# Two spectral layers on eight cores: the last row transform, the order of the work behind x's last load, and which operand of layer 1 moves

## The diff under test

The last pair's row transform is two halves, issued ahead of the column transform of the pair before; the order of TensorE's and ScalarE's work behind it changes, and the spectra of the last pair get a bank of PSUM of their own. On VectorE the second unit of weights is turned behind the moments and not ahead of them. The inverse's input from layer 0 is made in parts of 3, 4 and 1 blocks. Layer 1 is 24 products with 24 (32 read) columns of the scaled input stationary and 192 columns of the weights moving, in three banks; each bank is turned by a 32x32 transpose on VectorE and picked out by a copy on ScalarE.

```diff
-        taken = [m0, m1]
+        taken = [m0, m1, t1]
-        o1p = m1
+        o1p = [m1[:, :], t1[:, :], pa[:, 0:512]]
...
-                    sp.wait_ge(s_l1, 1)
+                    sp.wait_ge(s_l1, 3)
                 else:
-                    sp.wait_ge(s_o1t, 1)
+                    sp.wait_ge(s_o1t, 3)
...
+            def last_row_transform(s, half):
+                if half == 0:
+                    pe.wait_ge(s_rows, s - 1)
+                    pe.wait_ge(*loaded(2 * s))
+                pe.wait_ge(*loaded(2 * s + 1, half=half))
+                for j in (2 * half, 2 * half + 1):
...
-            def layer1():
-                pe.wait_ge(s_w1, 4 * 16)
-                pe.wait_ge(s_prod, 2)
-                for yq in range(3):
-                    for m in range(K1):
-                        for j in range(4):
-                            kx = 4 * yq + j
-                            last = nc.tensor.matmul(o1p[32 * j:32 * j + 32, 48 * yq + 4 * m:48 * yq + 4 * m + 4],
-                                                    w1_of(0, P, [[K1 * K1, C]], K1 * m + kx),
-                                                    const[:, 48 * kx + 4 * m:48 * kx + 4 * m + 4],
-                                                    start=True, stop=True)
+            def layer1(yq):
+                for half in range(2):
+                    for j in range(4):
+                        kx, col = 4 * yq + j, 192 * half
+                        last = nc.tensor.matmul(o1p[yq][32 * j:32 * j + 32, col:col + 192],
+                                                const[:, 48 * kx + 24 * half:48 * kx + 24 * half + 32],
+                                                w1_of(0, P, [[K1, 6], [K1 * K1, C]], 6 * K1 * half + kx),
+                                                start=(half == 0), stop=True, skip_group_check=True)
...
             turn_rows(NP - 2)
+            last_row_transform(NP - 1, 0)
+            last_row_transform(NP - 1, 1)
             col_transform(NP - 2)
-            last_row_transform(NP - 1)
+            turn_rows(NP - 1)
             take(1, (0,))
-            turn_rows(NP - 1)
+            col_transform(NP - 1)
             take(1, (1,))
-            col_transform(NP - 1)
+            moments()
             take(2)
-            moments()
             own_spectra()
-            own_input1()
...
                 if g == 0:
+                    own_input1()
                     own_energy()
...
+            inverse_input0(0)
             added_spectra(6, 8)
-            inverse_input0(range(0, 4))
+            added_input1(0)
             totals(1)
-            inverse_input0(range(4, 6))
-            added_input1()
-            inverse_input0(range(6, 8))
-            layer1()
-            inverse_input1()
+            added_input1(1)
+            inverse_input0(1)
+            inverse_input0(2)
...
             copy_cols(s - 1)
+            copy_rows(s)
             copy_halves(s - 1)
-            copy_rows(s)
-            copy_spectra(1)
             copy_cols(s)
             copy_halves(s)
+            copy_spectra(1)
             copy_spectra(2)
...
+            for yq in range(3):
+                act.wait_ge(s_o1w, yq + 1)
+                tile, at = o1w[yq]
+                copy(o1[:, 48 * yq:48 * yq + 48], view(tile, at, [[192, 2], [36, 6], [1, 4]])).then_inc(s_o1, 1)
...
             wide_squares()
-            turn_w0(0)
-            turn_w0(1)
+            turn_w0(0, (0,))
             wide_means()
+            turn_w0(0, (1,))
             variance()
             spectra_by_channel()
+            turn_w0(1)
...
-            dve.wait_ge(s_l1, 1)
-            nc.vector.tensor_copy(o1[:, :], o1p[:, 0:144]).then_inc(s_o1, 1)
-            dve.wait_ge(s_o1t, 1)
+            for yq in range(3):
+                dve.wait_ge(s_l1, yq + 1)
+                tile, at = o1w[yq]
+                nc.vector.transpose(tile[:, at:at + 384], o1p[yq][:, 0:384]).then_inc(s_o1w, 1)
+            dve.wait_ge(s_o1t, 3)
```

More of the change, by code:

```diff
@@ L246, in two_layers @@
         proj_in = ym[:, 0:C]
+        o1w = [(turn, 0), (turn, 512), (ym, 0)]
         sq_wide, dc_wide = ym[:, 0:P], ym[:, P:2 * P]
@@ L267, in two_layers @@
         ft, zb = pb[:, 0:512], pb[:, 512:1024]
-        taken = [m0, m1]
+        taken = [m0, m1, t1]
         ymix = [pb[:, 0:512], pb[:, 512:1024], m1[:, :], pa[:, 512:1024]]
-        inv0 = [pa[:, 0:512], pb[:, 0:512]]
+        inv0 = [(0, pa, 0, 3), (3, pb, 0, 4), (7, pb, 512, 1)]
         sx = m0
         lin = t1
-        o1p = m1
-        o1t = pa
+        o1p = [m1[:, :], t1[:, :], pa[:, 0:512]]
         g_rows = [pb[:, 0:512], pb[:, 512:1024]]
@@ L356, in two_layers @@
         s_l1 = sem("s_l1")
+        s_o1w = sem("s_o1w")
         s_o1 = sem("s_o1")
@@ L473, in row_transform @@
                     last.then_inc(s_fa, 1)
[L475 to L483, removed]
+            def last_row_transform(s, half):
[4 more added lines that the diff above has]
+                for j in (2 * half, 2 * half + 1):
+                    for i in range(2):
+                        last = row_part(s, i, j)
+                if half:
+                    last.then_inc(s_fa, 1)
             def turn_rows(s):
@@ L515, in take @@
                 p0, n = TAKES[g], TAKES[g + 1] - TAKES[g]
-                bank, at = taken[p0 // HALF], K0 * p0
-                col = 2 * K0 * (p0 % HALF)
+                bank, at = taken[g], K0 * p0
                 if 0 in parts:
                     pe.wait_ge(s_z, p0 + n)
-                    if g == 2:
-                        pe.wait_ge(s_spec, 2)
                     for i in range(2):
-                        dst = view(bank, col + K0 * i, [[2 * K0, n], [1, K0]])
+                        dst = view(bank, K0 * i, [[2 * K0, n], [1, K0]])
                         nc.tensor.matmul(dst, con(f"take_c{i}"), zall[:, at:at + K0 * n],
-                                         start=(p0 % HALF == 0 and i == 0), stop=False, skip_group_check=True)
+                                         start=(i == 0), stop=False, skip_group_check=True)
                 if 1 in parts:
                     for i in range(2):
-                        dst = view(bank, col + K0 * i, [[2 * K0, n], [1, K0]])
+                        dst = view(bank, K0 * i, [[2 * K0, n], [1, K0]])
                         at_sin = NP * K0 + at
@@ L531, in take @@
                                          stop=False, skip_group_check=True)
-                    nc.tensor.matmul(view(bank, col, [[2 * K0, n], [K0, 2]]), con("center"),
+                    nc.tensor.matmul(view(bank, 0, [[2 * K0, n], [K0, 2]]), con("center"),
                                      view(zall, at, [[K0, n], [0, 2]]), start=False, stop=True,
@@ L595, in added_spectra, with added_input1 @@
                                      start=False, stop=True, skip_group_check=True).then_inc(s_sx, 1)
[L597 to L604, removed]
-            def inverse_input0(part):
-                for k in part:
-                    last = nc.tensor.matmul(inv0[k // 4][0:64, P * (k % 4):P * (k % 4) + P], ym[:, 64 * k:64 * k + 64],
-                                            proj_bd[:, :], start=True, stop=True)
+            def added_input1(part):
+                if part == 0:
+                    pe.wait_ge(s_low1, 1)
+                    nc.tensor.matmul(lin[:, 0:K1 * C], con("add1", 0, P, 64), csb[0:64, 0:K1 * C], start=False,
+                                     stop=False, skip_group_check=True)
+                else:
+                    nc.tensor.matmul(lin[:, 0:C], con("add1_first", 0, P, 64), csb[0:64, 0:C], start=False, stop=False,
+                                     skip_group_check=True)
+                    nc.tensor.matmul(lin[:, 0:C], con("add1_swap", 0, P, 64), view(csb, 1, [[2, NP], [-1, 2]], 64),
+                                     start=False, stop=True, skip_group_check=True).then_inc(s_yl, 1)
+            def inverse_input0(part):
+                k0, bank, at, n = inv0[part]
+                for k in range(n):
+                    last = nc.tensor.matmul(bank[0:64, at + P * k:at + P * k + P],
+                                            ym[:, 64 * (k0 + k):64 * (k0 + k) + 64], proj_bd[:, :], start=True,
+                                            stop=True)
                 last.then_inc(s_cst, 1)
@@ L618, in totals, with inverse_input1 @@
                     last.then_inc(s_tot, 1)
-            def layer1():
-                pe.wait_ge(s_w1, 4 * 16)
-                pe.wait_ge(s_prod, 2)
-                for yq in range(3):
-                    for m in range(K1):
-                        for j in range(4):
-                            kx = 4 * yq + j
-                            last = nc.tensor.matmul(o1p[32 * j:32 * j + 32, 48 * yq + 4 * m:48 * yq + 4 * m + 4],
-                                                    w1_of(0, P, [[K1 * K1, C]], K1 * m + kx),
-                                                    const[:, 48 * kx + 4 * m:48 * kx + 4 * m + 4],
```

(48 more changed lines are left out.)

## What the kernel has to compute

```python
# layer 0, layer 1: x = x + conv(group_norm(x))
x_ft = rfftn(x)                                            # layer 0: 32 x 32 modes kept
out_modes = einsum('bcij,oijc->boij', x_ft[:, :, :32, :32], Wc)   # Wc = proj . (coeff_real + i coeff_imag)
x = x + irfftn(out_modes, padded)
x_ft = rfft2(x)                                            # layer 1: 12 x 12 low and 12 x 12 high modes
lo = einsum('bixy,ioxy->boxy', x_ft[:, :, :12, :12], w1)
hi = einsum('bixy,ioxy->boxy', x_ft[:, :, -12:, :12], w2)
x = x + irfft2(lo and hi, padded)
```

## Where the time went without the edit

| what | value |
|---|---|
| time, median of 3 (lowest to highest) | 308.38 us (307.43 to 310.88) |
| the profiled execution: its time, the span of its slowest core | 311.67 us, 309.6 us |
| busy share of the span: PE, DVE, ACT, POOL | 77%, 55%, 32%, 6% |
| DMA: read, written, mean over the span | 59.76 MB, 33.55 MB, 301 GB/s |
| last product of the squares of x ends (DVE L870) | 111.8 us |
| first loads of the second part of the weight ring issued (SPq L393) | 131.93 us |
| rows of the inverse start (PE L649) | 177.50 us |
| first add on DVE (L989) | 184.29 us |

### Its profile

The page is one execution under the profiler, slowest core; times in us unless marked ns, Lnnn a source line. Parts: engine busy times, 40 slices in busy tenths (PEclk is TensorE's granted clock), DMA queues, the critical chain, the costliest instruction groups (busy, mean ns, idle before and its releaser), DMA issues.

```text
span 309.6 us, 4277 instructions; the slowest of 8 cores (301.0 to 309.6 us)
## 1 busy us (share of the span) xinstructions
PE 237.1 (77%) x1620; PEld 128.4 (41%) x1620; DVE 171.4 (55%) x270; ACT 99.7 (32%) x207; POOL 19.5 (6%) x43
## 2 busy tenths in 40 slices
PE   0459988888999893975794499999999999995000
PEld 0113443334543453853474345554555545543000
DVE  0314334433453654846610159999999999998000
ACT  1234666555675522584411012112121121210000
POOL 0000000000000000688000000000000000000000
PEclk9989999999999997585555579999999999999555
DMA  6999999999999999679997299999999999999992
GB/s 162 310 339 358 330 344 338 341 339 349 346 327 326 314 253 249 166 169 237 229 237 322 91 379 225 312 313 313 341 363 399 351 349 356 346 344 355 352 394 123
DMA packets 13892, 93.59 MB, mean 302 GB/s; under 512 B 1968, under 2 KB 2096, under 8 KB 3248
## 3 DMA queue, kind: packets, MB, share of 16 engines
q1 hardware_dynamic: 8976, 59.77, 61.6%
q10 hardware_dynamic: 4896, 33.56, 32.0%
HBM read 59.76 MB, written 33.55 MB: 301 GB/s over the span
## 4 chain that ended last, share of the span: by engine, by line
DMA 24%; issue 19%; DVE 18%; PE 16%; SPq 14%; ACT 1%; DVEq 0%; ACTq 0%
DVE xres L989 15%; DMA xres<-in_x_dram 11%; SPq L411 11%; DMA xres<-n_L_conv_coeff_imag_dram 9%; PE pa L460 4%; DMA xres<-n_L_conv_coeff_real_dram 3%; SPq L393 2%; PE m L627 2%; PE pb L649 1%; DVE xres L922 1%; PE m L546 1%; DVE gs L981 1%; PE pb L500 1%; PE pb L572 1%; PE pa L608 1%
## 5 line engine op out<-in xcount | busy, mean ns | idle before, releaser
L460 PE MATMUL pa<-xres,const 128*64 128x512 f32 x256 | 65.8, 640 | 22.5 <-DMA xres<-in_x_dram 22.5
L870 DVE SCALAR_TENSOR_TENSOR junk_d<-xres 128x1024 bf16<-128x1024 f32 x34 | 41.7, 1225 | 70.0 <-DMA xres<-in_x_dram 69.4
L721 ACT ACTIVATE gs<-pb 128x512 fp32r<-128x512 f32 x32 | 19.4, 607 | 97.4 <-PE m L664 30.5
L649 PE MATMUL pb<-spec,zall 112*32 112x512 f32 x256 | 37.4, 660 | 0.7 <-issue 0.7
L460 PEld LDWEIGHTS pa<-xres,const 128*64 128x64 f32 x256 | 17.7, 144 | 48.5 <-issue 48.2
L730 ACT ACTIVATE junk_a<-xres 128x1024 bf16<-128x1024 f32 x30 | 31.6, 1054 | 7.0 <-DMA xres<-in_x_dram 6.5
L989 DVE TENSOR_TENSOR xres<-t,xres 128x512 f32<-128x512 f32 x42 | 26.9, 683 | 1.7 <-PE t L664 1.4
L922 DVE STREAM_TRANSPOSE xres<-xres 128x1024 f32<-128x1024 f32 x16 | 18.9, 1221 | 15.7 <-DMA xres<-n_L_conv_coeff_imag_dram 11.1
L989 DVE TENSOR_TENSOR xres<-m,xres 128x512 f32<-128x512 f32 x42 | 26.9, 682 | 0.3
L989 DVE TENSOR_TENSOR xres<-pa,xres 128x512 f32<-128x512 f32 x40 | 25.6, 682 | 0.3
L981 DVE TENSOR_TENSOR gs<-pb,gs 64x512 fp32r<-64x512 f32 x32 | 22.2, 695 | 3.7 <-ACT gs L721 2.8
(11 more groups left out here) (110 smaller groups left out, 206.5 us busy)
## 6 DMA issues: line engine op xcount, KB each, us to landing
xres<-in_x_dram SPq DMA_DIRECT2D x43, 1024.0 KB, 31.9
out_dram<-xres ACTq DMA_DIRECT2D x29, 1024.0 KB, 26.7
xres<-n_L_conv_coeff_real_dram SPq DMA_DIRECT2D x16, 256.0 KB, 24.1
xres<-n_L_conv_coeff_imag_dram SPq DMA_DIRECT2D x16, 256.0 KB, 16.8
out_dram<-xres ACTq DMA_DIRECT2D x4, 512.0 KB, 5.1
xres<-in_L_conv_w_real_dram SPq DMA_DIRECT2D x2, 576.0 KB, 15.8
xres<-in_L_conv_w_imag_dram SPq DMA_DIRECT2D x2, 576.0 KB, 18.5
xres<-in_x_dram SPq DMA_DIRECT2D x2, 512.0 KB, 32.4
```

Of the source, the lines that this page charges most:

```text
L460: return nc.tensor.matmul(fa[s % 2][64 * i:64 * i + 64, :], con("row_dft", 64 * j, 64), xres[:, at:at + W], start=(j == 0), stop=(j == NJ ...
L649: last = nc.tensor.matmul(g_rows[q % 2][32 * t:32 * t + 32, :], lhs, row_inv[0:INV_K, H * (t % 2):H * (t % 2) + H], start=True, stop=True)
L721: return nc.scalar.activation(dst, src, ACT.Copy, scale=scale)
L870: nc.vector.scalar_tensor_tensor(junk_d[:, :].bitcast(BF16), xs, 1.0, xs, ALU.mult, ALU.mult, accum_out=sq[:, col:col + 1]).then_inc(s_sqd, 1)
```

## Timing with the edit

The kernel now needs 2.8% less time.

The kernel after takes 301.22 us (median of 4 runs, 299.03 to 302.11) against 309.38 us before (4 runs, 307.43 to 310.88): ratio 0.9715, 95% interval 0.9671 to 0.9759, or 8.8 us less (0.0285 x 309.4). In the profiled execution the slowest core's span is 299.9 us instead of 309.6, 9.7 us less.

The account below looks back on a forecast made before the run. The prediction took DMA to bound the kernel's end: closing 5 us of idle time at layer 1 and 4 us at the first hole gives 308.4 - 9 = 299.4 us. It forecast 299.5 us, 8 times in 10 between 295 and 304.

Parts of the forecast that it names:

- DMA sets the end, so only its idle time counts: Whole kernel: DMA bounds the end, bytes unchanged, so the change is worth the DMA idle time removed before the tail.
- Layer 1 shrinks from 12.0 to 4.9 us, worth 5 us: Layer 1 on TensorE: 48 instructions of 192 columns take 4.9 us, regaining 5 us of DMA's 6.4 us idle there.
- One more hop, a transpose and a copy behind layer 1, costs about 1 us: Behind layer 1, on the path to the adds: the added transpose and copy cost about 1 us.
- 4 us of DMA's first hole, at 125 us, are regained: VectorE, layer 0: moments ahead of turning the second weight unit start mixing 4 to 5 us sooner, regaining 4 of 4.6.
- The way to a slower kernel: Layer 1: strided weights, no group overlap, 15.4 us; with the first gain lost too, 311.8 us; slower by over 1%: 0.03.
- the sum of 9 us: Whole kernel: 5 us regained at layer 1 plus 4 us at the first hole, taken off 308.4 us.

## Review

### Why the prediction was right in its sum, and where its terms were not

**The main cause.** Behind x's last load the kernel's end follows DMA's idle time, and the change took 8.4 us of it away (10.1 to 1.7 us from 110 to 195 us, mean of the cores) for 8.8 us of time. Most is layer 1: with its new form alone the kernel took 302.8 us against 309.4 (ratio 0.977), 7.1 us less. There TensorE had spent 12.0 us (9.7 to 10.9 on the cores other than the slowest) on 288 pairs of a weight load and a product that it works off in 5.0 us; for 6.9 us it stood in two pauses, behind bursts of 136 and of 128 pairs, and the loads that follow layer 1 stood with it. With 48 pairs it takes 4.4 us. The new form cut into 144 products again, with neighbouring products on different column groups of TensorE's array, brought pauses of 3.44 and 1.34 us back and took 6.5 us more than the new kernel.

What the pauses wait for is, by all that the traces show, the next 16 KB packet of instructions. In the three kernels in which 288 such pairs came every 17 ns, the bursts broke after 136 or 137 and after 128 pairs on every core, and each of the 48 pauses ended 2.3 to 2.9 us after a packet had started on the queue that loads instructions, whether that was in the pause or ahead of it. That is an order of events, the same each time; no run changed the supply itself, and what sets the moment at which a packet is sent stays open.

**The steps of the prediction, one by one.**

- *DMA sets the end, so only its idle time counts.* Held, and shown: with three loads of x, of those that start behind layer 1, held until the first add, and nothing else changed, the kernel was 6.7 us slower than the new one, while the way to the first add was the same. The first add came 15.0 us sooner after the change (167.28 against 182.25 us), the end only 9.7.
- *Layer 1 shrinks from 12.0 to 4.9 us, worth 5 us.* The length was right (4.4 measured), its worth was mis-sized: 7.1 us with layer 1 alone. The hole in DMA's work beside it had been read from a window of 162 to 175 us, 6.4 us on one core (8.6 us there over the whole stretch); over the whole stretch from 150 to 195 us it was 7.3 us in the mean of the cores, and the new layer 1 alone left 0.9 of it. The reason given was also incomplete: the old 12 us were taken for work, when 6.9 of them were pauses.
- *One more hop, a transpose and a copy behind layer 1, costs about 1 us.* It didn't. From layer 1's last product to the rows of the inverse it was 2.6 us before and is 2.1 now, since the transposes and copies of the first two banks run under the products of the next. Those rows then took 1.98 us instead of 3.69: the granted clock was 1.00 over them (the full 2.4 GHz), behind a TensorE busy all through 155 to 160 us and for 2.78 of the 3.8 us after; before, it was 0.50 over them (1.2 GHz), behind the pauses.
- *The moments (the norm's sums) wait on VectorE behind the turning of the second unit of layer 0's weights; with that behind them, 4 us of DMA's first hole, at 125 us, are regained.* The cause was right: with that unit turned first again, the first hole was back, and the kernel was 3.0 us slower than the new one (0.9 to 5.1). The size was wrong: all of the reordering without layer 1 gave 2.1 us. The mixing came 8.3 us sooner, not 4 to 5, but the hole has no more than its idle time to give, and 4.6 us was that of the slowest core; the mean of the eight was 2.8 us.
- *The way to a slower kernel: a strided read of the weights, and column groups that don't overlap.* Eight products of 192 columns took 1.58 us, as many columns per us as the mixing's, read in runs of 32, at the same low clock (16 x 192 / 1.58 = 1944; 16 x 128 / 1.08 = 1896). So the groups overlapped, and at the low clock the stride cost nothing that can be seen. At the full clock it may: the mixing's 16 instructions then took 0.64 us, and layer 1's 16 still 1.66. The nearest case that was run: with six products in a row on the same column group, layer 1 took 11.5 us, and the kernel was within 1% of the one before.

So the sum of 9 us was met by 8.8 because one term was 2 us too small and the other 2 us too large; that the two errors cancelled is luck. The mechanism, idle DMA time closed in two places, is what the runs show; the split between the two places was not.

### What to carry to other kernels

When the end is set by DMA, count its idle time over the whole stretch and over all cores, and price a change by how much of it is closed; how much sooner an engine is done says little. A long row of tiny matmuls has a cost that its busy time doesn't show: look for pauses without a releaser after every 128 pairs of weight load and product, and turn the product round so that the long side moves. On an in-order engine, work that waits for a late load belongs behind everything that is ready sooner.

### What the runs showed of the hardware

- A long row of short instructions on TensorE stops at fixed counts. With pairs of weight load and product every 17 ns, 128 pairs last 2.2 us, and the pauses behind them were 1.3 to 4.3 us long; each of the 48 pauses of three kernels ended 2.3 to 2.9 us after a 16 KB packet of instructions had started. With pairs every 40 ns there was no pause on six cores, and one of 0.26 and of 0.75 us on two. Pauses included, 288 pairs took 9.3 to 12.0 us in these three kernels, 32 to 42 ns for one pair.
- How neighbouring products are spread over the column groups counts. 288 pairs of 32 moving columns took 5.0 us of work with the groups in turns and 11.5 us with six in a row on the same group, the latter for the most part at twice the clock. The Trainium skill ("TensorEngine Tiling (Array Packing)", section "Key Properties") states that different tiles can load weights and multiply in parallel; the run in turns agrees, at 17 ns a pair against 40.
- A product whose moving operand is read with a stride of 576 bytes between neighbours (144 elements) ran at the mixing's pace at the low clock, 1.58 us for 16 instructions of 192 columns. At the full clock it stayed there, 1.56 to 1.67 us, while the mixing went from 1.08 to 0.64 us for 16 instructions of 128 columns. That the stride is what holds it isn't shown; no run read the same columns without it.
- A load issued while no other load or store of the core was moving started moving 0.9 to 1.0 us after its issue on four cores and 2.6 to 3.1 us after it on the other four, in the kernel with the reloads held.
